# Zero rows loaded by DMA, and GRU recurrence, output projection and spectral transform merged into one block with a token-contiguous gate product

## The chip, the cores and the metric

The kernel runs on one core of a Trainium2 chip. The metric is the device time of one execution in microseconds. All data are float32.

## What is computed

The reference takes x of shape (16, 16, 16, 96), that is 16 images of 16 by 16 tokens with 96 channels, through four layers, each with a residual:

```python
p = layernorm(x) @ w_in + b_in                      # layer 0: 3x3 depthwise convolution, four exponential
local = depthwise_conv3x3(p)                        # averages, projection, then a GELU MLP
mixed = 0.25 * (lr + rl + tb + bt) + local
x = x + (layernorm(mixed) @ w_out + b_out); x = x + mlp(x)
x = x + window_attention(layernorm(x)); x = x + mlp(x)   # layer 1
x_inner, z = split(layernorm(x) @ w_in.T)           # layer 2: four GRU chains over the 256 tokens
y = silu(fwd(x_inner) + bwd(x_inner)) * silu(z)     # the gate product
x = x + y @ w_out.T
s = rfft2(layernorm(x)); o = block_mlp(s)           # layer 3: spectral mixing, then an MLP
x = x + irfft2(o); x = x + mlp(layernorm(x))
```

The four GRU chains (two GRUs, two directions each) are serial over 256 tokens. In the program `silu` is a sigmoid (ACT) times its argument, so the gate product has four factors.

## The kernel before, in words

The program is a chain of blocks; inside one block every engine has its own instruction list and engines meet through semaphores, and all engines meet at a block's end. Tokens of one image lie on 128 partitions in two halves, so `x` is (128, 32 tiles, 96). SBUF buffers `arena`, `scratch` and `work` are reused by all blocks. Matrices with 96 contracted rows are padded to 128 partitions, with a bias row (row 96) and zeros below; the zeros have to be written by somebody.

- **Start and convolution** (L206 to L400). POOL fills `scratch` with zeros (L228). DVE takes the statistics of the 32 tiles (L237). In the second block DVE finishes the layer norm (`finish_stats_vector`, L102 to L112, with one square root on ACT), writes the normalised rows (L315), PE transposes them (L375), ACT copies them out (L347), DVE writes seven shifted copies (L323 to L329), and PE convolves (L387, L389). Before the first convolution PE waits for `taps_ready`: POOL multiplies `conv_k` by `conv_in` into `conv_w` (L293, L296), and then POOL clears rows 96 to 127 of eight buffers (L301) and sets two rows of ones (L303, L304). SP issues all weight loads in one list, and stops in the middle of it until POOL has cleared (`padding_clear`).
- **Projection of layer 0, MLP `m0`, attention, MLP `m1`**. `mlp()` is one function: layer norm, filler matmuls on PE (`keep_clock`, L85), transposes (L583), first matrix (L590), GELU on ACT, second matrix (L599), residual on DVE. POOL adds the bias to `x` (L520). `m0` and `m1` have an `aside` that POOL runs first: `clear_values` clears 768 columns of `arena` on 128 partitions (L607), `clear_spectrum` 6912 columns on 32 partitions (L846).
- **GRU preparation** (L858 to L920). POOL clears `work` and `scratch` whole (L858, L859). DVE normalises, PE multiplies the input matrices together (L902) and transposes (L912), ACT places the result as `x_norm_t` (L889).
- **Recurrence** (L969 to L1139). 256 steps. Each step runs PE, ACT (L1083, L1085, L1088) and DVE (L1124, L1131, L1133, L1135) in turn; POOL keeps the states (L983 to L990). The gate product lies in `y_gate`, indexed (half, token, image), images innermost. In the first half of the steps DVE writes the gate part into it every other step (`gate_product`, L1113, 64 times). In the second half, from step 136 on and every other step, POOL multiplies `y_gate` by the state (`gate_by_state`, L975), and DVE then by the sigmoid of the state (`y_product`, L1119). There are 60 such pairs inside the steps and 4 behind them. In DVE's list `y_product` stands between L1124 and L1131.
- **Output projection** (L1145 to L1172), its own block: for each image PE multiplies 128 tokens of `y_gate` by `gru_out` (four matmuls, L1156), DVE adds to `x` (L1167) and takes statistics (L1172). A token of one image is 16 elements from the next.
- **Transform** (L1186 to L1225), its own block: statistics, then per image rows (DVE, L1213), DFT (PE, L1252), placing (ACT, L1236), negation (DVE, L1219), at last one addition (L1225). POOL clears the pads of three weight buffers and of `o_freq` (L1191, L1192). SP loads the mixing bias eight times with 16-fold repetition (L1198).
- **Mixing, inverse transform, MLP `m3`** (L1284 on). `m3` has no `aside`.

What sets the order on an engine is the order in which its list is written, nothing else.

Of the kernel before, what the change touches and what calls it, by code (L numbers as in the profile page):

```python
# [20 lines left out]
TOK = SIDE * SIDE  # L21
# [98 lines left out]

def build(nc, A):
    ctx = ExitStack()
    with ctx:
# [3 lines left out]
        def sem(name):  # L127
# [7 lines left out]
        state_sum, y_gate = (arena[0:C, q * 2 * TOK * IMAGES:(q + 1) * 2 * TOK * IMAGES].rearrange("p (q t b) -> p q t b", q=2, b=IMAGES)  # L135
                           for q in range(2))
# [7 lines left out]
        x_norm_t = sb("x_norm_t", [P, TOK, IMAGES])  # L144

# [31 lines left out]
        stats = Stats(sb, "stats")  # L177
        x_rows = sb("x_rows", [P, 2, 4 * C])
# [20 lines left out]
        padding_clear = sem("padding_clear")  # L199
# [6 lines left out]
        with nc.Block() as block:  # L206
# [24 lines left out]
            def _(dve):  # L231
                dve.memset(proj_w[:, :, :], 0.0).then_inc(padding_clear, 1)
# [14 lines left out]
        with nc.Block() as block:  # L247
            @block.sync
            def _(sp):
                load(sp, "out", conv_out[0:C, :, :], A["L0_conv_w_out"].rearrange("(k p) c -> p k c", p=C))  # L250
                load(sp, "out", conv_out[C:C + 1, 0, :], A["L0_conv_b_out"])
                load(sp, "out", x[:, :, :], A["x_win"])
# [7 lines left out]
                load(sp, "attn", qkv_w[0:C, :], A["L1_conv_qkv_w"])  # L260
                sp.wait_ge(padding_clear, 9)
                load(sp, "attn", qkv_w[C:C + 1, :], A["L1_conv_qkv_b"])
# [12 lines left out]
                load(sp, "gru", gru_z[0:C, :, :], A["gru_z"].rearrange("p (k c) -> p k c", k=2))  # L275
# [3 lines left out]
                load(sp, "gru", gru_wx[C:C + 1, :, :], A["gru_bih"])  # L279
                load(sp, "gru", gru_wh[0:C, :, :], A["gru_whh"].rearrange("j p g -> p j g"))  # L280
                load(sp, "gru", gru_wh[C:C + 1, :, :], A["gru_bhh"])
                load(sp, "mix", dft[:, :, :], A["dft"])
                load(sp, "mix", idft[0:C, :, :, :], A["idft"])
                load(sp, "mix", block_mask[:, :], A["block_mask"])
                load(sp, "mix", mix_w[:, :, :, :], A["mix_w"])
                sp.wait_ge(loaded["out"], counts["out"])

            @block.gpsimd
            def _(pool):
                pool.wait_ge(loaded["conv"], counts["conv"])  # L290
                pool.wait_ge(loaded["taps"], counts["taps"])

                pool.tensor_tensor(conv_w[:, 0:6, :].rearrange("p (a r) i -> p a r i", r=3),  # L293
                                   conv_k[:, 0:6, :].rearrange("p (a r) i -> p a r i", r=3),
                                   conv_in[:, 0:2, None, :].broadcast_to([P, 2, 3, INNER]), ALU.mult)
                pool.tensor_tensor(conv_w[0:PIXEL_ROWS, 6, :], conv_k[0:PIXEL_ROWS, 6, :], conv_in[0:PIXEL_ROWS, 2, :],  # L296
                                   ALU.mult).then_inc(taps_ready, 1)
                pool.wait_ge(taps_ready, 1)
# [3 lines left out]
                pool.wait_ge(padding_clear, 9)  # L302
                pool.memset(h_cols[C:C + 1, :, :], 1.0)  # L303
                pool.memset(x_norm_t[C:C + 1, :, :], 1.0)  # L304

            @block.vector
            def _(dve):
                finish_stats_vector(dve, stats, C, s_sum, s_var, s_dev)

                def step(k, odd, live):  # L310
                    if live(0):
# [5 lines left out]
                        op.then_inc(rows_ready, 1)  # L317
                    if live(1):
# [47 lines left out]
            def _(pe):  # L366
                keep_clock(pe, bank[7], zeros, 2)

                def step(k, odd, live):
# [7 lines left out]
                    if live(2):  # L377
                        i, j = k - 2, odd
                        if k == 2:
                            pe.wait_ge(taps_ready, 1)  # L380
                        pe.wait_ge(shifts_ready, i + 1)
# [107 lines left out]
        def mlp(name, layer, src, g_col, b_col, next_loads, out=None, aside=None):  # L489
# [8 lines left out]
            with nc.Block() as block:  # L498
                @block.sync
                def _(sp):  # L500
                    for kind in next_loads:
# [9 lines left out]
                def _(pool):  # L511
                    if aside is not None:
                        aside(pool).then_inc(aside_done, 1)
                        pool.wait_ge(aside_done, 1)

# [89 lines left out]
        def clear_values(pool):  # L605

            return pool.memset(v_exp[:, :, :], 0.0)  # L607
# [236 lines left out]
        def clear_spectrum(pool):  # L844

            return pool.memset(spec_all[C:P, :], 0.0)  # L846
# [6 lines left out]
        T_BANKS = (bank[0], bank[1], bank[6], bank[7])  # L853
        with nc.Block() as block:
# [69 lines left out]
        cols_n = CHAINS * IMAGES  # L924
        stride = BANK // cols_n
        natural = "p (c b) -> p c b"
        h_t = work[:, :, 0:cols_n].rearrange("p j (c b) -> p j c b", b=IMAGES)
# [547 lines left out]
```

## Time and profile before

| | |
|---|---|
| median of 3 runs (lowest, highest) | 1131.88 us (1130.5, 1133.6) |
| the profiled execution, and its span | 1134.27 us, 1132.5 us |
| busy PE, DVE, ACT, POOL | 1012.8, 631.6, 488.9, 346.4 us |
| mean granted TensorE clock | 0.97 |

### The profile page before, as it was taken

The numbers are of one execution on the slowest core, as the hardware profiler recorded it, in microseconds if no ns is written. First come the engines' busy times: TensorE is split into PE (matmuls) and PEld (weight loads), VectorE is DVE, ScalarE is ACT, GpSimd is POOL, SyncE is SP. The second block draws the span as 40 slices with busy tenths as digits, with TensorE's granted clock in tenths as the row PEclk, the third lists the DMA queues.
The fourth block names the chain that finished last, engine by engine and source line by source line (L and its number), as shares of the span: only waits on it lengthen the run. The fifth ranks groups of instructions, "written<-read, shape, count | busy, mean of one in ns | idle before, by whom it ended". The sixth has DMA issues, their size and how long they took to land. (4 is left out here: it accounts for less than half of the span.)

```text
span 1132.5 us, 48586 instructions
## 1 busy us (share of the span) xinstructions
PE 1012.8 (89%) x21310; PEld 735.7 (65%) x21310; DVE 631.6 (56%) x2172; ACT 488.9 (43%) x1518; POOL 346.4 (31%) x728
## 2 busy tenths in 40 slices
PE   2999999888888697899999999999999998887898
PEld 0999877566666475666666666666666666854556
DVE  8444563489998635444444444444554545368641
ACT  0122355377777453544444344344444444034253
POOL 7000011278888512111111111233333333124320
PEclk9999999999999898799999999999999999579999
DMA  6500000000000000000000000000000000041101
GB/s 206 136 1 1 1 1 1 2 2 2 2 3 2 1 1 1 3 5 4 5 4 4 5 4 5 4 5 5 4 5 4 4 5 5 1 63 33 33 15 42
DMA packets 13489, 17.87 MB, mean 16 GB/s; under 512 B 8873, under 2 KB 11676, under 8 KB 12926
## 3 DMA queue, kind: packets, MB, share of 16 engines
q1 hardware_dynamic: 12522, 12.49, 4.6%
q8 instruction: 168, 2.75, 1.0%
q10 hardware_dynamic: 756, 2.28, 0.5%
q14 instruction: 43, 0.35, 0.1%
HBM read 11.42 MB, written 1.57 MB: 11 GB/s over the span
## 5 line engine op out<-in xcount | busy, mean ns | idle before, releaser
L1010 PE MATMUL bank<-gru_wx,x_norm_t 128*16 128x96 f32 x4096 | 154.6, 248 | 0.0
L1124 DVE TENSOR_TENSOR scratch<-scratch,bank 128x96 f32<-128x96 f32 x256 | 65.1, 254 | 140.8 <-ACT scratch L1083 139.5
L1083 ACT ACTIVATE scratch<-bank 128x96 f32<-128x96 f32 x256 | 64.3, 251 | 176.4 <-PE bank L1016 176.4
L1016 PE MATMUL bank<-gru_wh,scratch 128*16 128x96 f32 x4096 | 135.9, 250 | 1.2 <-DVE scratch L1131 0.6
L1016 PE MATMUL bank<-gru_wh,work 128*16 128x96 f32 x4096 | 136.1, 249 | 0.2 <-issue 0.2
L1016 PEld LDWEIGHTS bank<-gru_wh,scratch 128*16 128x16 f32 x4096 | 74.5, 95 | 61.9 <-DVE scratch L1131 58.9
L1131 DVE TENSOR_TENSOR scratch<-bank,work 96x64 f32<-96x64 f32 x256 | 56.5, 221 | 95.0 <-PE bank L1062 95.0
L1056 PE MATMUL bank<-pick,scratch 128*32 128x64 f32 x1536 | 80.5, 231 | 27.5 <-DVE scratch L1124 18.2
L1056 PEld LDWEIGHTS bank<-pick,scratch 128*32 128x32 f32 x1536 | 39.3, 108 | 92.4 <-DVE scratch L1124 92.2
L1010 PEld LDWEIGHTS bank<-gru_wx,x_norm_t 128*16 128x16 f32 x4096 | 95.9, 97 | 0.1
L983 POOL COPY arena<-work 96x32 f32<-96x32 f32 x128 | 26.6, 208 | 223.9 <-DVE work L1135 223.9
L1016 PEld LDWEIGHTS bank<-gru_wh,work 128*16 128x16 f32 x4096 | 77.3, 96 | 25.9 <-issue 0.4
L1088 ACT ACTIVATE scratch<-bank 96x64 f32<-96x64 f32 x256 | 56.3, 220 | 80.9 <-PE bank L1056 80.9
L989 POOL TENSOR_TENSOR arena<-arena,work 96x32 f32<-96x32 f32 x128 | 31.8, 249 | 165.9 <-DVE work L1135 165.9
L1085 ACT ACTIVATE scratch<-bank 128x96 f32<-128x96 f32 x256 | 64.3, 251 | 38.2 <-PE bank L1016 2.2
L387 PE MATMUL bank<-conv_w,scratch 128*128 128x192 f32 x384 | 70.1, 334 | 10.3 <-DVE scratch L329 10.3
L1062 PE MATMUL bank<-pick,scratch 128*32 128x64 f32 x1536 | 74.4, 220 | 0.1
L599 PEld LDWEIGHTS bank<-mlp_w,scratch 128*128 128x128 f32 x576 | 67.7, 192 | 10.0 <-issue 10.0
L387 PEld LDWEIGHTS bank<-conv_w,scratch 128*128 128x128 f32 x384 | 64.8, 196 | 10.7 <-issue 10.7
L590 PE MATMUL bank<-h_cols,mlp_w 96*128 96x512 f32 x144 | 67.3, 604 | 0.0
L599 PE MATMUL bank<-mlp_w,scratch 128*128 128x96 f32 x576 | 67.2, 274 | 0.0
L542 DVE TENSOR_TENSOR x<-bank,x 128x384 f32<-128x384 f32 x24 | 13.4, 558 | 93.8 <-PE bank L599 93.8
(163 smaller groups left out, 2042.9 us busy)
## 6 DMA issues: line engine op xcount, KB each, us to landing
arena<-in_mix_b SPq DMA_DIRECT2D x8, 216.0 KB, 8.9
arena<-arena SPq DMA_DIRECT2D x36, 48.0 KB
arena<-in_x_nat ACTq DMA_DIRECT2D x4, 384.0 KB, 4.9
x<-in_x_win SPq DMA_DIRECT2D x1, 1536.0 KB
out_x<-x SPq DMA_DIRECT2D x8, 192.0 KB, 1.9
mix_w<-in_mix_w SPq DMA_DIRECT2D x1, 1296.0 KB, 11.9
gru_wih<-in_gru_wih SPq DMA_DIRECT2D x2, 432.0 KB
conv_k<-in_conv_k ACTq DMA_DIRECT2D x1, 672.0 KB, 7.5
```

The lines of the kernel that those rows point to most:

```text
L387: pe.matmul(acc, beside[:, j, t // 3, :, :].rearrange("p r c -> p (r c)")[:, first:first + P], conv_w[:, t, :], start=(t == 0), stop=False)
L590: pe.matmul(H_BANK[q][:, :], mlp_w1[:, layer, q * P:(q + 1) * P], h_cols[0:C, j, :], start=True, stop=True).then_inc(up_done, 1)
L599: op = pe.matmul(acc, hidden[:, j, q, h * P:(h + 1) * P], mlp_w2[:, layer, q, :], start=(q == 0), stop=(q == HK - 1))
L1010: pe.matmul(out[32 * c:32 * c + IMAGES, :], x_norm_t[:, s if c < 2 else TOK - 1 - s, :], gru_wx[:, c, gate * C:(gate + 1) * C], start=True ...
L1016: op = pe.matmul(out[32 * c:32 * c + IMAGES, :], state[:, c, :], gru_wh[:, c, gate * C:(gate + 1) * C], start=start, stop=stop, skip_group ...
L1056: op = pe.matmul(PRE[turn // stride][rows_q, t, :, :], gated[:, rows_q], pick[:, :], start=False, stop=True, skip_group_check=True)
L1062: op = pe.matmul(ZT[rows_q, :, :], update[:, rows_q], pick[:, :], start=True, stop=True)
L1083: act.activation(reset, R_PS, ACT.Sigmoid).then_inc(factors_ready, 1)
L1085: act.activation(update, Z_PS, ACT.Sigmoid).then_inc(update_ready, 1)
L1088: act.activation(cand, PRE[turn // stride][:, turn % stride, :, :], ACT.Tanh, scale=-1.0).then_inc(cand_ready, 1)
L1124: dve.tensor_tensor(gated, reset, N_PS, ALU.mult).then_inc(gated_ready, 1)
L1131: dve.tensor_tensor(kept[0:C, :, :], ZT, h_t[0:C, odd, :, :], ALU.mult).then_inc(parts_ready, 1)
```

## The change

Every fill of pad rows is gone from POOL's list except the two small ones that hold state. Rows below 96 of the weights now come with the weights themselves (the host adds the zero rows to the arrays), and the remaining pads are filled by SP's DMAs from two constant arrays, `ones_row` and `blank`. The product for `conv_w` is DVE's, between the rows of image 1 and the first shifted copies. Recurrence, projection and transform are one block: the projection of image k and the DFT of image k-6 alternate on PE, and statistics are finished for teams of four images. `y_gate` is indexed (half, image, token), tokens innermost. The mixing bias is loaded once, on 8 rows, and a matrix `spread` repeats it in the matmul. The gates of the recurrence move to other columns of `scratch` and `work`, so that the pads there can be cleared during the recurrence.

```diff
-        state_sum, y_gate = (arena[0:C, ...].rearrange("p (q t b) -> p q t b", q=2, b=IMAGES) for q in range(2))
+        state_sum = arena[0:C, 0:2 * TOK * IMAGES].rearrange("p (q t b) -> p q t b", q=2, b=IMAGES)
+        y_gate = arena[0:C, 2 * TOK * IMAGES:4 * TOK * IMAGES].rearrange("p (q b t) -> p q t b", q=2, b=IMAGES)
...
+                act.preload_act_table(ACT.Sqrt)
...
-                sp.wait_ge(padding_clear, 9)
+                load(sp, "out", h_cols[C:P, :, :], A["ones_row"][:, 0:2 * BANK].rearrange("p (j n) -> p j n", j=2))
+                load(sp, "attn", qkv_w[:, :], A["qkv_w"])
+                for part in range(4):
+                    load(sp, "gru", x_norm_t[C:P, part * TOK // 4:(part + 1) * TOK // 4, :], ...)
...
-            @block.gpsimd
-            def _(pool):
-                pool.tensor_tensor(conv_w[:, 0:6, :]..., conv_k..., conv_in..., ALU.mult)
-                pool.tensor_tensor(conv_w[0:PIXEL_ROWS, 6, :], ...).then_inc(taps_ready, 1)
-                for padded in (qkv_w[C:P, :], gru_wx[C:P, :, :], gru_wh[C:P, :, :], gru_z[C:P, :, :],
-                               gru_out[C:P, :, :], idft[C:P, :, :, :], h_cols[C:P, :, :], x_norm_t[C:P, :, :]):
-                    pool.memset(padded, 0.0).then_inc(padding_clear, 1)
...
+                    if k == 1:
+                        dve.wait_ge(loaded["conv"], counts["conv"])
+                        dve.tensor_tensor(conv_w[:, 0:6, :]..., conv_k..., conv_in..., ALU.mult)
+                        dve.tensor_tensor(conv_w[0:PIXEL_ROWS, 6, :], ...).then_inc(taps_ready, 1)
...
-                    if aside is not None:
-                        aside(pool).then_inc(aside_done, 1)
+                    if aside is not None:
+                        aside(sp).then_inc(aside_done, 16)
...
-        mlp("m1", 1, x, A2_G, A2_B, ("gru",), aside=clear_spectrum)
+        mlp("m1", 1, x, A2_G, A2_B, ("gru",))
...
-                pool.memset(work[:, :, :], 0.0)
-                pool.memset(scratch[:, :], 0.0)
+                pool.memset(work[:, :, first_free:first_free + cols_n], 0.0)
+                pool.memset(scratch[:, kept_at:kept_at + 2 * cols_n], 0.0)
...
+        pads = [(arena[C:P, 0:11520], 5), (scratch[C:P, 0:gates_at], 2), (work[C:P, 1, 0:first_free], 1)]
+        TEAM = 4
+        lag_rows, lag_spec = TEAM + 1, TEAM + 2
...
+                pe.wait_ge(gate_ready, TOK // 4)
+                pe.wait_ge(loaded["mix"], counts["mix"])
+                keep_clock(pe, bank[7], zeros, 5)
+                pe.wait_ge(y_ready, state_slots)
+                for k in range(IMAGES + lag_spec):
+                    if k < IMAGES:
+                        at_least(pe, added, k - 3)
+                        ...
+                    if k >= lag_spec:
+                        i = k - lag_spec
+                        pe.wait_ge(rows_ready, i + 1)
+                        at_least(pe, placed_spec, i - 1)
+                        ...
...
+            def _(sp):
+                for pad, parts in pads:
...
+                sp.wait_ge(out_done, 1)
+                sp.dma_start(mix_bias, A["mix_b"]).then_inc(bias_loaded, 16)
...
+                for k in range(IMAGES + lag_rows):
+                    if k < IMAGES:
+                        dve.wait_ge(out_done, k + 1)
...
+                        if k % TEAM == 0:
...
+                    if k >= lag_rows:
+                        i = k - lag_rows
...
+                        at_least(dve, spec_done, i - 1)
...
+                    if k > lag_rows + 1:
+                        i = k - lag_rows - 2
+                        dve.wait_ge(placed_spec, i + 1)
...
-            def _(pool):
-                for w in full_w:
-                    pool.memset(w[C:P, :, :], 0.0)
-                pool.memset(o_freq[C:P, :, :, :], 0.0)
...
-                        pe.matmul(MIX_BANK[j][:, 0:step_cols], ident[:, :], mix_out[:, ...], ...)
+                        pe.matmul(MIX_BANK[j][:, 0:step_cols], spread[:, :], mix_bias[:, ...], ...)
```

The eight pad DMAs of SP copy from `blank`. Inside the last block PE's two parts are the projection of image k and the DFT of image i; DVE adds image k to `x`, takes the statistics of image k-1, writes the rows of image k-5 and negates image k-7. `finish_group_start` and `finish_group_end` are the layer-norm finish of L102 to L112 on 8 tiles, split in two where the square root on ACT lies.

How the lists change at three places. POOL, second block on; before:

```order
L293 TENSOR_TENSOR conv_w<-conv_k,conv_in 128x1152
L296 TENSOR_TENSOR conv_w<-conv_k,conv_in 105x192
L301 MEMSET qkv_w 32x288
L301 MEMSET gru_wx 32x1152
L301 MEMSET gru_wh 32x1152
L301 MEMSET gru_z 32x192
L301 MEMSET gru_out 32x192
L301 MEMSET idft 32x768
L301 MEMSET h_cols 32x1024
L301 MEMSET x_norm_t 32x4096
L303 MEMSET h_cols 1x1024
L304 MEMSET x_norm_t 1x4096
```

And now:

```order
L252 MEMSET scratch 128x4096
L229 UNCONDITIONAL_BRANCH
L529 UNCONDITIONAL_BRANCH
L535 ISA
L535 TENSOR_TENSOR x<-x,b_rows 128x384 x8
```

POOL has nothing at all between the first fill and the bias additions of `m0`. DVE at the same place, from the reciprocal of the layer norm to the first shifted copies; before:

```order
L112 RECIPROCAL stats_rstd<-stats_tmp 128x32
L315 TENSOR_SCALAR x_rows<-arena,stats_mean,stats_rstd 128x96 x4
L323 COPY scratch<-scratch 96x16x15
L324 COPY scratch<-scratch 32x256
L325 COPY scratch<-scratch 64x256
```

And now:

```order
L112 RECIPROCAL stats_rstd<-stats_tmp 128x32
L323 TENSOR_SCALAR x_rows<-arena,stats_mean,stats_rstd 128x96 x4
L328 TENSOR_TENSOR conv_w<-conv_k,conv_in 128x1152
L331 TENSOR_TENSOR conv_w<-conv_k,conv_in 105x192
L338 COPY scratch<-scratch 96x16x15
```

The two products stand ahead of the copies that the first convolution waits for. DVE behind the recurrence, from the projection's additions to the first rows of the transform; before:

```order
L1167 TENSOR_TENSOR x<-bank,x 128x192
L1172 BN_STATS stats_raw<-x 128x6 x4
L1145 UNCONDITIONAL_BRANCH
L1202 UNCONDITIONAL_BRANCH
L102 TENSOR_TENSOR stats_tmp<-stats_raw 128x32
L103 TENSOR_TENSOR stats_mean<-stats_raw 128x32
L104 TENSOR_TENSOR stats_tmp<-stats_raw 128x32
L106 TENSOR_SCALAR stats_mean<-stats_mean 128x32
L107 SCALAR_TENSOR_TENSOR stats_tmp<-stats_tmp 128x32
L108 TENSOR_SCALAR stats_tmp<-stats_tmp 128x32
L110 TENSOR_TENSOR stats_tmp<-stats_tmp 128x32
L112 RECIPROCAL stats_rstd<-stats_tmp 128x32
```

And now:

```order
L1229 BN_STATS stats_raw<-x 128x6 x2
L125 TENSOR_TENSOR stats_tmp<-stats_raw 128x8
L126 TENSOR_TENSOR stats_mean<-stats_raw 128x8
L127 TENSOR_TENSOR stats_tmp<-stats_raw 128x8
L129 SCALAR_TENSOR_TENSOR stats_tmp<-stats_tmp 128x8
L130 TENSOR_SCALAR stats_tmp<-stats_tmp 128x8
L131 TENSOR_SCALAR stats_mean<-stats_mean 128x8
L133 TENSOR_TENSOR stats_tmp<-stats_tmp 128x8
L1224 TENSOR_TENSOR x<-bank,x 128x192
L1229 BN_STATS stats_raw<-x 128x6 x2
L138 RECIPROCAL stats_rstd<-stats_tmp 128x8
L1245 TENSOR_SCALAR x_rows<-x,stats_mean,stats_rstd 128x96 x2
```

The block's end (the two branches) is gone, and the first rows of the transform follow the sixth addition (five images and one more) instead of the sixteenth.

## Rows read from the trace of the kernel before

**Rows 1.** The page, part 1: busy us (share of the span) x instructions

```profile
PE 1012.8 (89%) x21310; PEld 735.7 (65%) x21310; DVE 631.6 (56%) x2172; ACT 488.9 (43%) x1518; POOL 346.4 (31%) x728
```

**Rows 2.** Timeline of DVE, start of the convolution; columns: start us, duration us

```profile
10.89 2.48 DVE L106 TENSOR_SCALAR stats_mean<-stats_mean 128x32 f32<-128x32 f32 x1
...
18.97 3.58 DVE L326 COPY scratch<-scratch 64x240 f32<-64x240 f32 x1
...
28.86 0.28 DVE L326 COPY scratch<-scratch 64x240 f32<-64x240 f32 x1
```

**Rows 3.** Timeline of POOL, the last fill of the same block

```profile
23.39 3.63 POOL L304 MEMSET x_norm_t<- 1x4096 f32 x1
```

**Rows 4.** Source L106, its 8 executions: ns min/median/max

```profile
L106 DVE TENSOR_SCALAR stats_mean<-stats_mean x8: 181/555/5930, 10.9 to 1080.3; 128x32 f32<-128x32 f32 x8
```

**Rows 5.** Timeline of PE, start of the convolution

```profile
10.39 3.75 PE L85 MATMUL bank<-zeros 128*128 128x512 f32 x4 [10.39 <-PEq L206]
15.50 0.66 PE L375 MATMUL bank<-ident,x_rows 128*96 128x128 f32 x2 [1.36 <-DVE x_rows L315]
...
27.59 4.18 PE L387 MATMUL bank<-conv_w,scratch 128*128 128x192 f32 x12 [10.32 <-DVE scratch L329]
```

**Rows 6.** Timeline of DVE, then PE, start of the MLP `m3`

```profile
1079.75 0.21 DVE L102 TENSOR_TENSOR stats_tmp<-stats_raw 128x32 f32<-128x32 f32 x1 [0.30 <-PEq L1284]
...
1081.53 5.98 DVE L534 TENSOR_SCALAR x_rows<-arena,stats_mean,stats_rstd 128x96 f32<-128x96 f32 x16
...
1084.76 2.74 PE L590 MATMUL bank<-h_cols,mlp_w 96*128 96x512 f32 x6
```

**Rows 7.** Timeline of PE, start of the MLP `m1`

```profile
381.28 4.43 PE L85 MATMUL bank<-zeros 128*128 128x512 f32 x6 [0.90 <-PEq L639]
...
391.77 4.24 PE L590 MATMUL bank<-h_cols,mlp_w 96*128 96x512 f32 x6
395.85 0.60 PE L583 MATMUL bank<-ident,x_rows 128*96 128x128 f32 x4
```

**Rows 8.** Timeline of PE, then ACT, preparation of the GRU

```profile
439.62 4.09 PE L902 MATMUL bank<-gru_wih,gru_in 96*96 96x288 f32 x16 [1.67 <-PEq L498]
...
448.33 11.31 ACT L889 ACTIVATE x_norm_t<-bank,cols 96x128 f32<-96x128 f32 x32 [1.75 <-PE bank L912]
```

**Rows 9.** Timeline of PE behind the recurrence: projection, DFT

```profile
967.78 28.10 PE L1156 MATMUL bank<-gru_out,arena 96*128 96x96 f32 x128 [4.14 <-PEq L969]
...
1005.43 17.65 PE L1252 MATMUL bank<-dft,x_rows 128*96 128x288 f32 x60 [1.88 <-DVE x_rows L1213]
```

**Rows 10.** Timeline of DVE, the same stretch, one image each, and the last instruction

```profile
973.33 0.36 DVE L1167 TENSOR_TENSOR x<-bank,x 128x192 f32<-128x192 f32 x1 [1.05 <-PE bank L1156]
973.60 0.41 DVE L1172 BATCH_NORM_STATS2 stats_raw<-x 128x6 f32<-128x96 f32 x2
...
1014.61 0.57 DVE L1213 TENSOR_SCALAR x_rows<-x,stats_mean,stats_rstd 128x96 f32<-128x96 f32 x2
1015.39 0.29 DVE L1219 TENSOR_SCALAR arena<-arena 96x144 f32<-96x144 f32 x1 [0.22 <-ACT arena L1236]
...
1024.12 0.23 DVE L1225 TENSOR_SCALAR arena<-arena,stats_tmp 96x16 f32<-96x16 f32 x1
```

**Rows 11.** Windows: width, busy PE, PEld, DVE, ACT, POOL, PEclk, DMA, GB/s

```profile
136.00:140.00 4.00, 4.00 (x38) 3.95 (x38) 3.72 (x16) 3.05 (x6) 0.00 (x0) 1.00 0.00 0
968.00:972.00 4.00, 4.00 (x20) 4.00 (x20) 0.77 (x3) 0.00 (x0) 0.00 (x0) 0.53 0.00 0
```

**Rows 12.** Timeline of one recurrence step with gate product, POOL and DVE

```profile
953.17 0.45 POOL L975 TENSOR_TENSOR arena<-arena 96x128 f32<-96x128 f32 x1
...
953.73 0.29 DVE L1119 TENSOR_TENSOR arena<-arena,scratch 96x128 f32<-96x128 f32 x1 [0.27 <-POOL arena L975]
...
954.00 0.22 DVE L1131 TENSOR_TENSOR scratch<-bank,work 96x64 f32<-96x64 f32 x1
```

**Rows 13.** Source L642, POOL's copy that reads 48 bytes apart

```profile
L642 POOL COPY bias<-bias_raw x1: 1547/1547/1547, 207.7 to 207.7; 128x768 f32<-128x768 f32 x1
```

More of the change, by code:

```diff
@@ L177, in build @@
         stats = Stats(sb, "stats")
+        dc_shift = sb("dc_shift", [C, 1])
         x_rows = sb("x_rows", [P, 2, 4 * C])
@@ L1069, in _ @@
                 recurrence(pe, step, turns=2 * stride)
+                pe.wait_ge(gate_ready, TOK // 4)
[5 more added lines that the diff above has]
+                        at_least(pe, added, k - 3)
+                        for h in range(HALVES):
+                            for q in range(2):
+                                op = pe.matmul(OUT_BANK[k % 4][:, h * C:(h + 1) * C], y_gate[:, q, h * P:(h + 1) * P, k],
+                                               gru_out[0:C, q, :], start=(q == 0), stop=(q == 1))
+                        op.then_inc(out_done, 1)
+                    if k >= lag_spec:
+                        i = k - lag_spec
+                        pe.wait_ge(rows_ready, i + 1)
+                        at_least(pe, placed_spec, i - 1)
+                        for h in range(HALVES):
+                            op = pe.matmul(SP_BANK[i % 2][0:C, 0:SPEC], rows[i % 2][:, h, :], dft[:, h, :], start=(h == 0), stop=(h == 1))
+                        op.then_inc(spec_done, 1)
+            @block.sync
+            def _(sp):
+                for pad, parts in pads:
+                    width = pad.shape[1] // parts
+                    for q in range(parts):
+                        sp.dma_start(pad[:, q * width:(q + 1) * width], A["blank"][:, 0:width]).then_inc(cleared, 16)
+                sp.wait_ge(cleared, 16 * sum(parts for _, parts in pads))
+                sp.wait_ge(loaded["mix"], counts["mix"])
+                sp.wait_ge(out_done, 1)
+                sp.dma_start(mix_bias, A["mix_b"]).then_inc(bias_loaded, 16)
+                sp.wait_ge(bias_loaded, 16)
             @block.scalar
@@ L1101, in _ @@
                     state_sigmoid(slot)
+                act.preload_act_table(ACT.Sqrt)
+                for k in range(1, IMAGES + lag_spec + 1):
+                    if k <= IMAGES and k % TEAM == 0:
+                        team = k // TEAM - 1
+                        tiles = slice(team * GROUP_TILES, (team + 1) * GROUP_TILES)
+                        act.wait_ge(s_var, team + 1)
+                        act.activation(stats.tmp[:, 3, tiles], stats.tmp[:, 1, tiles], ACT.Sqrt).then_inc(s_dev, 1)
+                    if k > lag_spec:
+                        i = k - lag_spec - 1
+                        act.wait_ge(spec_done, i + 1)
+                        for q in range(2):
+                            op = act.activation(spec[:, :, 1 + q, i], SP_BANK[i % 2][0:C, q * FREQS:(q + 1) * FREQS],
+                                                ACT.Copy, scale=cols[:, F1_G:F1_G + 1])
+                        op.then_inc(placed_spec, 1)
             @block.vector
@@ L1139, in _ @@
                     y_product(slot)
[L1142 to L1163 removed]
+                dve.tensor_scalar(dc_shift[:, :], cols[:, F1_B:F1_B + 1], float(SIDE), None, ALU.mult).then_inc(shift_ready, 1)
+                for k in range(IMAGES + lag_rows):
                     if k < IMAGES:
@@ L1242, in _ @@
-            @block.tensor
-            def _(pe):
-                keep_clock(pe, bank[7], zeros)
-                def step(k, odd, live):
-                    if live(1):
-                        i, j = k - 1, 1 - odd
-                        pe.wait_ge(rows_ready, i + 1)
-                        at_least(pe, placed, i - 1)
-                        for h in range(HALVES):
-                            op = pe.matmul(SP_BANK[j][0:C, 0:SPEC], rows[j][:, h, :], dft[:, h, :], start=(h == 0), stop=(h == 1))
-                        op.then_inc(spec_done, 1)
-                pipeline(pe, IMAGES, 2, step)
+                    if k > lag_rows + 1:
+                        i = k - lag_rows - 2
+                        dve.wait_ge(placed_spec, i + 1)
+                        dve.tensor_scalar(spec[:, :, 0, i], spec[:, :, 2, i], -1.0, None, ALU.mult)
@@ L1261, in build @@
+                for i in range(IMAGES - 2, IMAGES):
+                    dve.wait_ge(placed_spec, i + 1)
+                    dve.tensor_scalar(spec[:, :, 0, i], spec[:, :, 2, i], -1.0, None, ALU.mult)
+                dve.wait_ge(placed_spec, IMAGES)
+                dve.wait_ge(shift_ready, 1)
+                dve.tensor_scalar(spec[:, 0, 1, :], spec[:, 0, 1, :], dc_shift[:, :], None, ALU.add)
         steps = FREQS // FSTEP
```

198 lines of the change are left out of this document (87 added, 111 removed).

## The prediction

> **What bounds the kernel now.** I read the page first: PE is busy 89% of the span and POOL 31% [rows 1], so what counts is where PE stands still or runs slowly, and who keeps it waiting. Then I went through the timelines of each engine, block by block, for the four places where PE idles.
>
> At the start of the convolution PE waits 10.32 us for the last of DVE's seven shifted copies [rows 5]. One of these copies takes 3.58 us, and the same copy of the next image 0.28 [rows 2]. What differs is POOL, which is filling pads until 27.02 [rows 3]. The layer-norm instruction L106 shows the same: 181 ns when POOL is idle, up to 5930 when POOL fills [rows 4]. So POOL's fills cost nothing on POOL and several microseconds each on DVE. Such a fill stands at the start of the convolution, of `m1`, of the GRU preparation and of the transform; that of `m0` is 768 columns and lies under PE's filler.
>
> Behind the recurrence the projection takes 28.10 us and PE is busy all the time [rows 9], but at a granted clock of 0.50 to 0.53 [rows 11], the lower level of 1.2 GHz; PE had idled 4.14 us before it [rows 9]. The projection of layer 0 (filler ahead, 97 rows instead of 96) shows 1.00 [rows 11]. The transform waits until the projection has ended, and ends at 1024.35 [rows 10].
>
> The recurrence itself, some 500 us, is a serial chain, and the change touches it at one place only, the gate product.
>
> **Part 1, start of the convolution.** Before, the first convolution begins at 27.59 [rows 5]. Without POOL's product and fills the layer-norm finish needs what `m3` shows, 1.78 us from the first instruction to the rows [rows 6], so rows begin at 12.2. PE's filler runs to 10.39 + 3.75 = 14.14 [rows 5] and is now the later one; from there the transposes and the copy-out need about 1.3 us, so DVE may start its copies at 15.4. Its own new work, 1152 + 192 columns for `conv_w`, is put at about 1.1 ns a column from the 3.63 us of a 4096-column fill as the floor (0.89 ns) and L1167's 0.36 us for 192 columns as the ceiling (1.9 ns) [rows 3, 10]: 1.5 us, between 12.2 + 1.1 and 14.8, ahead of the copies and hidden. Seven copies at 0.29 [rows 2] end at 17.5, and the convolution starts at 17.6. PE is the bound from there to the block's end, so this is **-10.0 us**. If the products were not hidden, it would be -8.5; if the first passes also ran at full clock (4.18 us for twelve is the slow rate), -11.5.
>
> **Part 2, `m1`.** The rows are no longer late: 381.28 + 1.78 = 383.1. The filler then ends last, at 385.71 [rows 7], the transposes and copy-out take 1.4 more, and the first matrix starts at 387.1 instead of 391.77. As PE does not idle in between, I take it at full clock, 2.6 us to the next transposes instead of 4.1 [rows 6, 7]: 389.8 instead of 395.85. **-6.0**, with -4.6 if the clock falls anyway.
>
> **Part 3, GRU preparation.** The two whole fills shrink to 128 columns each. PE's products of the input matrices end at 443.71 [rows 8]; rows are ready before. ACT, busy without a gap for 11.31 us, sets the end, and starts 0.7 us behind PE, at 444.4 instead of 448.33 [rows 8]: **-4.0**, more only if the clock also returns before the recurrence (-5.5).
>
> **Part 4, projection and transform.** Filler of ten records: four took 3.75 us at the slow level [rows 5], so ten take 4.7 at the full one and cover the 4.14 us for which PE idled [rows 9]. The projection starts at about 968.2, 0.4 later. At full clock one image takes half of 28.10/16, that is 0.88 us, and a DFT 1.1 (60 records in 17.65, of which the first are slow) [rows 9]. DVE does 0.36 + 0.41 + 0.57 + 0.29 per image [rows 10] and a quarter of a layer-norm finish, at most 1.78/4 [rows 6]: about 2.0 with overlaps, as much as PE's 1.98. The two wait for each other in turn, so I take 2.1 per image where both parts run.
> - Turns 0 to 6 up to the first DFT: the sixth projection is done at 973.5, but DVE needs the first team's finish, then the rows: 975.9.
> - Turns 7 to 15, with both parts: 9 x 2.1, to 994.8.
> - The last six DFTs, with the last team's finish in between, and the last placing and negation: 10.2, to 1005.
>
> Against 1024.35 this is **-19.3**. Bounds: PE alone at full clock, 968.2 + 16 x 1.98 + 1, gives 1000.9 or -23.4; all at the lower level, 968.2 + 16 x 3.96 + 1, gives 1032.6 or +8.2. The pads that POOL filled here (until 1005) and SP's repeated bias loads no longer stand in the way; the new pad DMAs lie in the 500 us of the recurrence on an idle queue, and nobody waits for them. The bias matmul keeps its 192 columns. If the DMA cover were gone, mixing would have to wait for 2 MB; nothing suggests it.
>
> **Part 5, the recurrence.** DVE's `y_product` starts when POOL's L975 has ended, and L1131 starts as it ends, at 954.00 [rows 12]: no slack. L1131 is the step's chain. In the new layout L975 reads and writes `y_gate` 1024 bytes apart. No row shows that for POOL; the nearest is a copy that reads 48 bytes apart, 1547 ns for 768 columns or 2.0 ns each [rows 13], against 0.89 for a fill [rows 3]. So 1.1 ns more for each of 128 columns, 0.14 us, on 60 steps: **+8.5**. Ends: 0 if 0.45 us is not bound by access; +17 if writing pays the same. I take the middle, since only the read has a row. For DVE, L1219 reads and writes 192 bytes apart and moves 144 columns in 0.29 us [rows 10], while L1119 moves 128 contiguous ones in 0.29 [rows 12]: no surcharge taken. In the first half, the product on DVE has room ahead of L1131 and costs nothing.
>
> A rule speaks against this part: the Trainium skill ("Advanced Engine Details and Errata", section SBUF Cachelines) says that SBUF is read in lines of 16 bytes and that an access to a new line each time pays a penalty. By it, DVE would pay as POOL does; L1219's 0.29 us does not bear this out, though its stride is smaller.
>
> **Sum.** -10.0 - 6.0 - 4.0 - 19.3 + 8.5 = -30.8 against the profiled execution's 1134.27 (span 1132.5 and 1.8 around it), so 1103.5. The median of the three runs is 2.4 lower; against it I forecast 1131.9 - 30.8 = **1101 us**.
>
> **Rivals.**
> - *No price for the stride* (20%): L975's 0.45 us is mostly a fixed cost. Then -39.3: 1092.6. For it: 3.5 ns a column is far above a fill's 0.89.
> - *DVE pays too* (10%): L1119 doubles, 0.29 x 60 = 17.4 more, 1118. Against it: L1219.
> - *The clock falls in the tail* (8%): PE idles about 2 us ahead of the first DFT, the clock drops as it did in the 4.14 us before the projection, and stays at 0.5. Then +8.2 instead of -19.3: 1128.6, a change of 0.3%. For it: the 28.10 us at 0.50 with PE always busy. Against it: the DFT ran at the full clock before with more gaps, and the projection of layer 0 holds 1.00. The Trainium skill ("TensorE: Matmul & The Clock Gate", section What's actually happening) says that activity releases the throttle; by that a fallen clock would return by itself and cost little. The 28.10 us at the lower level speak against it.
> - *Slower* (3%): L975 and L1119 together grow so much that the recurrence loses more than the rest gains. The rest is -39.3, so it decides at 39.3/60 = 0.65 us a step: L975 from 0.45 to 1.1. At 0.75 a step: 1131.9 - 39.3 + 45 = 1137.6. For it: zero slack [rows 12] and unseen 1024-byte strides. Against it: it needs 4.6 times the surcharge of rows 13.
> - *The fills were not the cause* (4%): DVE's slow instructions stay slow beside the DMAs. Then only part 4 and 5 remain, -10.8: 1121. Against it: L106 in `m3` with POOL idle, 181 ns [rows 4, 6].
>
> **Numbers.** Forecast 55%, rivals as given. A measurement of this kernel can tell about 0.3% (3.4 us) from no change. Faster 0.93, the same 0.04 (half of the fallen clock), slower 0.03. The range of 1089 to 1117 takes in the missing stride price with a tail of -23, and most of the case in which DVE pays; it leaves out the fallen clock, the slower case and the fills' rival.
>
> **What would show it.** The first convolution at 17 to 19 us; L106 at 0.18 to 0.25 us in all blocks; the first matrix of `m1` near 387 minus the 10 gained; a granted clock of 1.00 through the projection; the last negation about 37 us behind the last recurrence step; L975 between 0.5 and 0.7 us and steps with a gate product 0.14 us longer than those without. Wrong would be: a clock of 0.5 there, an L975 above 0.8, or a DVE that stays slow while POOL is idle.

## The result, and the profile after

The changed kernel takes **1115.3 us** (median of 4 runs, 1113.6 to 1115.9) against 1132.45 for the kernel before in the same comparison: a ratio of 0.985, 95% interval 0.983 to 0.987. That is 17.1 us less; 30.8 less were forecast. The profiled span falls from 1132.5 to 1113.8 us. By stages, from the two timelines (the marks are the starts of the first convolution, the second transposes of `m1`, the first gated product of the recurrence, DVE's last new state, the last instruction of the transform and the first of `m3`):

| stage | before | after | difference | forecast |
|---|---|---|---|---|
| start of the convolution | 27.59 | 17.39 | -10.2 | -10.0 |
| from there to the second transposes of `m1` | 368.26 | 361.25 | -7.0 | -6.0 |
| rest of `m1`, GRU preparation | 68.49 | 65.82 | -2.7 | -4.0 |
| recurrence | 499.75 | 508.86 | +9.1 | +8.5 |
| projection and transform | 60.03 | 40.76 | -19.3 | -19.3 |
| mixing and inverse transform | 55.63 | 66.80 | **+11.2** | 0 |

Four stages came out within 1 us of their forecast, the GRU preparation missed by 1.3, and a sixth, to which the prediction gave one sentence, lost 11 us. Two of the near ones turned out to be near for other reasons than those given, as the experiments show.

Timeline of DVE in the changed kernel, start of the convolution (columns: start us, duration us):

```profile
10.93 0.18 DVE L106 TENSOR_SCALAR stats_mean<-stats_mean 128x32 f32<-128x32 f32 x1
...
13.17 1.35 DVE L328 TENSOR_TENSOR conv_w<-conv_k,conv_in 128x1152 f32<-128x1152 f32 x1
14.44 0.35 DVE L331 TENSOR_TENSOR conv_w<-conv_k,conv_in 105x192 f32<-105x192 f32 x1
15.21 0.28 DVE L338 COPY scratch<-scratch 96x240 f32<-96x240 f32 x1 [0.42 <-ACT scratch L362]
...
16.11 0.28 DVE L341 COPY scratch<-scratch 64x240 f32<-64x240 f32 x1
...
16.98 0.27 DVE L344 COPY scratch<-scratch 32x225 f32<-32x225 f32 x1
```

L106, 2.48 us before [rows 2], takes 0.18; the slow copy of 3.58 (now L341) takes 0.28 like its neighbours; the two products (1.70 us) lie ahead of the copies, whose wait is for ACT. All executions of L106 by source:

```profile
L106 DVE TENSOR_SCALAR stats_mean<-stats_mean x7: 181/181/181, 10.9 to 1061.6; 128x32 f32<-128x32 f32 x7
```

Before, these ranged from 181 to 5930 ns [rows 4]. Timeline of PE at the three places of rows 5, 7 and 8:

```profile
17.39 3.75 PE L403 MATMUL bank<-conv_w,scratch 128*128 128x192 f32 x12 [2.59 <-DVE scratch L344]
...
376.07 2.74 PE L605 MATMUL bank<-h_cols,mlp_w 96*128 96x512 f32 x6
378.64 0.60 PE L598 MATMUL bank<-ident,x_rows 128*96 128x128 f32 x4
...
422.42 5.78 PE L917 MATMUL bank<-gru_wih,gru_in 96*96 96x288 f32 x16 [1.67 <-PEq L514]
```

In `m1` the first matrices run at the full rate, 2.74 us instead of 4.24 [rows 7]. In the GRU preparation L917 took 5.78 instead of 4.09 [rows 8], at a granted clock of 0.57 in the window 424 to 428: here 1.7 us of the gain were lost.

PE from the end of the recurrence through the start of mixing, the same kernel (in a PE row, `8*128` stands for the rows and columns of the stationary operand, the weights, and `8x192` behind it for the rows and columns of the moving one; x2 are two records, so one matmul):

```profile
952.80 4.56 PE L85 MATMUL bank<-zeros 128*128 128x512 f32 x10
957.28 6.49 PE L1111 MATMUL bank<-gru_out,arena 96*128 96x96 f32 x56
964.99 1.21 PE L1119 MATMUL bank<-dft,x_rows 128*96 128x288 f32 x4 [1.22 <-DVE x_rows L1245]
966.03 1.03 PE L1111 MATMUL bank<-gru_out,arena 96*128 96x96 f32 x8
...
994.60 2.81 PE L85 MATMUL bank<-zeros 128*128 128x512 f32 x6 [1.57 <-PEq L1000]
999.06 0.59 PE L1320 MATMUL bank<-x_norm_t,spread 8*128 8x192 f32 x2 [1.65 <-DVE scratch L1269]
...
1003.00 1.00 PE L1320 MATMUL bank<-x_norm_t,spread 8*128 8x192 f32 x2
1003.93 1.51 PE L1327 MATMUL bank<-work 128*32 128x96 f32 x32
```

The filler reaches up to the projection, and the first seven images take 6.49 us, 0.93 each, against 28.10/16 = 1.76 before [rows 9]. The last three rows show the loss: from the third step of mixing on, the bias matmul takes 1.00 us instead of 0.59 and the block matmuls behind it 1.51 instead of 0.87. The windows of that stretch (width, PE's busy time, granted clock, DMA share, GB/s):

```profile
996.00:1000.00 4.00, 2.35 (x26) 1.00 0.00 0
1000.00:1004.00 4.00, 3.71 (x64) 0.61 0.11 29
1004.00:1008.00 4.00, 4.00 (x67) 0.50 0.20 48
...
1036.00:1040.00 4.00, 4.00 (x56) 0.50 0.15 38
...
1048.00:1052.00 4.00, 4.00 (x14) 1.00 0.02 4
```

The clock is at its lower level, 1.2 GHz, for 40 us, with PE busy all the time, and returns in the inverse transform, which begins at 1040.97 and whose matmuls have 384 columns. Before the change it was 1.00 throughout mixing, as PE's window there shows:

```profile
1028.00:1076.00 48.00, 38.80 (x656) 1.00 0.16 39
```

### The profile page after: what moved, and what is told of

Its sections match the earlier page's. It is cut to its first block and busy times, and to the rows that moved or that the text cites. A ratio compares the mean times of both kernels' runs of the same rounds, so it can differ in the third digit from the quotient of the medians.

```text
span 1113.8 us, 48591 instructions
## 1 busy us (share of the span) xinstructions
PE 1009.9 (91%) x21314; PEld 734.1 (66%) x21314; DVE 607.9 (55%) x2198; ACT 488.5 (44%) x1521; POOL 307.4 (28%) x710
## 3 DMA queue, kind: packets, MB, share of 16 engines
HBM read 13.32 MB, written 1.57 MB: 13 GB/s over the span
## 5 line engine op out<-in xcount | busy, mean ns | idle before, releaser
L535 POOL TENSOR_TENSOR x<-x,b_rows 128x384 f32<-128x384 f32 x24 | 24.1, 1002 | 247.6 <-DVE x_rows L549 247.6
```

## The experiments

Medians against the kernel before in the same comparison (1131.4 to 1131.9); stages from each profiled execution, which for e2 and e3 was the fastest of its kernel, 4 us below the median:

| run | us | recurrence | projection, transform | mixing, inverse |
|---|---|---|---|---|
| changed kernel | 1115.3 | 508.9 | 40.8 | 66.8 |
| e1: bias matmul with 128 rows | 1106.7 | 511.7 | 40.7 | 55.6 |
| e2: twice the filler ahead of mixing | 1113.8 | 509.2 | 40.7 | 62.8 |
| e3: old layout of the gate product | 1117.5 | 502.2 | 51.2 | 62.9 |
| e4: e1 and e3 | 1108.3 | 504.9 | 51.5 | 57.2 |
| e5: before, new layout alone | 1140.1 | 505.8 | 58.5 | 55.6 |
| e6: before, filler alone | 1132.6 | 497.7 | 59.2 | 57.2 |
| e12: before, layout and filler | 1128.1 | 504.2 | 46.8 | 55.6 |
| e10: changed, without that filler | 1121.9 | 508.7 | 47.0 | 66.8 |
| e7: changed, POOL's fill back in `m1` | 1122.0 | 508.9 | 40.7 | 66.5 |
| e8: e1, layout in groups of 4 images | 1109.6 | 503.7 | 53.2 | 55.6 |
| e9: e1, groups of 2 images | 1099.2 | 502.7 | 41.1 | 55.6 |
| e11: e1, DVE's product a step later | 1098.9 | 502.8 | 40.8 | 55.6 |

### Mixing: the rows of the bias matmul, or the gaps ahead of it

e1 pads the stationary operand to 128 rows with zeros and lets the moving one take all of `x_norm_t`'s rows; e2 keeps 8 rows and lengthens the filler. Between the lines shown, code is left out (`...`).

```diff
-        mix_bias = x_norm_t[0:2 * CORNERS, :, :].rearrange("p t b -> p (t b)")[:, 0:FREQS // CORNERS * C]
-        spread = sb("spread", [2 * CORNERS, P])
+        bias_rows = x_norm_t[:, :, :].rearrange("p t b -> p (t b)")[:, 0:FREQS // CORNERS * C]
+        mix_bias = bias_rows[0:2 * CORNERS, :]
+        spread = sb("spread", [P, P])
...
-                        pe.matmul(MIX_BANK[j][:, 0:step_cols], spread[:, :], mix_bias[:, bass.ds(i * step_cols, step_cols)],
+                        pe.matmul(MIX_BANK[j][:, 0:step_cols], spread[:, :], bias_rows[:, bass.ds(i * step_cols, step_cols)],
...
-    spread = np.repeat(np.eye(2 * CORNERS), IMAGES, axis=1)
+    spread = np.repeat(np.eye(P)[:, 0:2 * CORNERS], IMAGES, axis=1)
```

```diff
-                keep_clock(pe, bank[7], zeros)
+                keep_clock(pe, bank[7], zeros, 6)
```

> The changed kernel, with the bias matmul of mixing padded from 8 rows to 128 (120 rows of zeros in the stationary operand; the result is the same). Theory A, few rows bring the clock down: granted clock 1.00 through mixing, the bias matmul 0.59 us and the 32 block matmuls 0.87 as before the change, mixing and inverse transform 55 us instead of 66.5, total 1104. Theory B, the gaps ahead of mixing bring it down and the rows do nothing: the clock is again 0.61 and then 0.50 from the second step on, 66.5 us, total 1115.

> The changed kernel with 8 rows, and twice the filler ahead of mixing (6 instead of 3, 5.6 us instead of 2.8, so that PE doesn't idle for 1.65 us before the first bias matmul, which begins about 1.1 us later). Theory A (few rows): the clock falls to 0.50 behind the filler, total 1115 to 1116. Theory B (gaps): the clock stays at 1.00 in mixing, total 1105.

e1 took 1106.7 us (ratio 0.977, 0.974 to 0.979), 8.6 less than the changed kernel, and mixing is back at 55.6. (The stage gains 11.2; the profiled recurrence is 2.8 longer, all of it in the first half of the steps, and no run shows why.) Its timeline of PE, then a window:

```profile
1006.04 0.59 PE L1321 MATMUL bank<-x_norm_t,spread 128*128 128x192 f32 x2
1006.57 0.87 PE L1328 MATMUL bank<-scratch,work 128*32 128x96 f32 x32
```

```profile
1004.00:1008.00 4.00, 4.00 (x107) 1.00 0.22 54
```

The gaps ahead of mixing (1.56 and 1.65 us, against 1.57 and 1.65) were the same as in the changed kernel, and so is the number of columns; only the rows differ, and the clock stays at 1.00 to the end of the program. e2 took 1113.8 (ratio 0.984, 0.981 to 0.986; single runs 1109.7 to 1114.7). In the profiled execution, the fastest, its filler removed the second gap, the clock held for the first eight steps, and fell behind a wait of 1.28 us for POOL. Timeline of PE and windows of e2:

```profile
1009.49 0.87 PE L1327 MATMUL bank<-scratch,work 128*32 128x96 f32 x32
1011.64 0.80 PE L1320 MATMUL bank<-x_norm_t,spread 8*128 8x192 f32 x2 [1.28 <-POOL work L1269]
1012.38 1.51 PE L1327 MATMUL bank<-work 128*32 128x96 f32 x32
```

```profile
1008.00:1012.00 4.00, 2.43 (x68) 0.99 0.21 53
1012.00:1016.00 4.00, 4.00 (x68) 0.50 0.15 37
```

The same wait of 1.28 us stands in the kernels with 128 rows. Timeline of PE in e9, which has e1's rows and is described below:

```profile
1006.32 0.69 PE L1321 MATMUL bank<-x_norm_t,spread 128*128 128x192 f32 x2 [1.28 <-POOL work L1270]
1006.94 1.51 PE L1328 MATMUL bank<-work 128*32 128x96 f32 x32
...
1010.46 0.59 PE L1321 MATMUL bank<-x_norm_t,spread 128*128 128x192 f32 x2
1010.98 0.87 PE L1328 MATMUL bank<-scratch,work 128*32 128x96 f32 x32
```

Here too the clock fell, but it was back two steps later. So both theories have a part. A wait went before a fall in e2 and in e9; what differs is the return. In the five profiled kernels with 8 rows the clock stayed down until the inverse transform, for 27 to 44 us (in e3 from its second fall on; the first was over within two steps). With 128 rows it didn't fall in mixing (e1, e8, e11, e12, the kernel before), or was back within two steps (e5, e6, e9), or fell in the last step (e4, and e6 a second time). The five profiled kernels with 8 rows (the changed one, e2, e3, e7, e10) need 62.8 to 66.8 us for mixing and inverse transform; of the five with 128 rows on the same base (e1, e4, e8, e9, e11) four need 55.6, and e4 57.2. The Trainium skill ("TensorE: Matmul & The Clock Gate", section What's actually happening) says that activity releases the throttle. The 40 us of unbroken matmuls at 0.50 don't agree with it as it stands. Between the changed kernel and e1, the rows of one matmul in 17 made the difference; by what path they act on the clock, no run shows.

### Projection: the clock, or the layout

e3 takes the layout back, e5 and e6 make each half of the edit in the kernel before, e12 both, and e10 leaves the filler out of the changed kernel. e4 is e3 with e1.

```diff
-        y_gate = arena[0:C, 2 * TOK * IMAGES:4 * TOK * IMAGES].rearrange("p (q b t) -> p q t b", q=2, b=IMAGES)
+        y_gate = arena[0:C, 2 * TOK * IMAGES:4 * TOK * IMAGES].rearrange("p (q t b) -> p q t b", q=2, b=IMAGES)
```

```diff
                 recurrence(pe, step, turns=2 * stride)
+                pe.wait_ge(gate_ready, TOK // 4)
+                keep_clock(pe, bank[7], zeros, 5)
```

> The changed kernel with the gate product laid out as before (images innermost), so that the recurrence reads and writes it in rows of 64 bytes and the projection's weights are read 64 bytes apart, as before the change. Theory: the recurrence is back at 499.8 us (9.1 less: POOL's product 0.45 us, DVE's 0.29), and the projection, with the filler ahead, holds the clock of 1.00; total 1106. Rival: the layout was what kept the projection at 0.50 before, so projection and transform take some 10 us more, the total is 1115 or above.

> Both edits, 128 rows in the bias matmul and the old layout of the gate product. If both theories hold (few rows bring the clock down; the layout is worth nothing to the projection): 1115.3 - 11.4 - 9.1 = 1095. If only the layout pays 1106, if only the rows 1104, if neither 1115.

e3 took 1117.5 (0.988, 0.985 to 0.990) and e4 1108.3 (0.978, 0.976 to 0.981): the theory of e3 fell and its rival held. The recurrence gained 7 us and the projection with the transform lost 10.4; of e4's two theories only the one on the rows paid, 9.2 us against e3. Timeline of PE and windows of e3:

```profile
948.15 12.31 PE L1111 MATMUL bank<-gru_out,arena 96*128 96x96 f32 x56
...
972.88 1.77 PE L1111 MATMUL bank<-gru_out,arena 96*128 96x96 f32 x8
```

```profile
956.00:960.00 4.00, 4.00 (x20) 0.50 0.00 0
...
972.00:976.00 4.00, 4.00 (x21) 1.00 0.00 0
```

The first seven images take 12.31/7 = 1.76 us each, though the clock falls from 1.00 to 0.50 in their midst (at 953.4), and one image by itself takes 1.77 at 1.00. With weights 64 bytes apart the clock made no difference. That asked for the two halves by themselves.

> The kernel before with one thing changed, the gate product laid out by tokens. The recurrence loses 7 to 9 us. Theory L, the projection was slow because its weights are read 64 bytes apart (in the run with the old layout an image takes 1.77 us at a granted clock of 1.00 and 1.76 at 0.50): without any filler it now takes 0.93 us per image, some 15 us instead of 28.1; total 1132 + 8 - 13 = 1127. Theory C, as the prediction had it, the clock of 0.50 made it slow and only the filler mends that: the projection takes 28 us again, total 1140.

> The kernel before with one thing changed, the five filler matmuls between the recurrence and the projection. Theory C (clock): the projection runs at 1.00 in some 14 us, total 1118. Theory L (layout): it takes 28 us whatever the clock, total 1132, no change.

> The kernel before with filler and layout together and nothing else. Alone the layout made it 8.3 us slower and the filler did nothing. If they are needed together, an image takes 0.93 us at a clock of 1.00 and the projection 15 us instead of 28: total 1132 + 8 - 13 = 1127. If something else of the change is needed as well (one block, finishing in teams), the projection stays near 28 and the total at 1140.

> The changed kernel without the five filler matmuls ahead of the projection. Theory, filler and layout are needed together: PE idles some 4 us, the clock falls to 0.50, an image takes 1.72 us as in the kernel before with the new layout alone, and tail and total are 6 to 20 us longer, 1121 to 1135. Rival, the layout alone lets the clock return in the first images: 1115 to 1118.

PE's projection in e5, e6 and e12, one fence each:

```profile
974.58 27.60 PE L1156 MATMUL bank<-gru_out,arena 96*128 96x96 f32 x128 [4.63 <-PEq L969]
```

```profile
962.91 4.56 PE L85 MATMUL bank<-zeros 128*128 128x512 f32 x10
967.77 28.10 PE L1159 MATMUL bank<-gru_out,arena 96*128 96x96 f32 x128 [0.30 <-PEq L969]
```

```profile
973.51 14.50 PE L1159 MATMUL bank<-gru_out,arena 96*128 96x96 f32 x128 [0.30 <-PEq L969]
```

The layout alone leaves 27.60 us, since PE idled 4.63 us and ran at 0.50; the filler alone leaves 28.10, since there strided weights set the pace. Theory C had the time of e5 right and theory L that of e6, and each failed on the other run; layout and filler together halve the projection, as was expected of e12: 14.50. In time: layout alone 1140.1 (1.008, 1.006 to 1.010, 8.3 us longer), filler alone 1132.6 (1.001, 1.000 to 1.002), both 1128.1 (0.997, 0.996 to 0.999). The rest of the tail's gain, 46.8 to 40.8, comes with what else the change does there (one block, the finish by teams, no fills and bias loads); no run takes these apart. In e10 (1121.9, 0.992, 0.989 to 0.993) the clock fell to 0.50 and the seven first images took 12.24 us, but it came back behind the first DFTs, so only 6.2 us of the tail were lost. e6 shows one more thing, in its windows of PE:

```profile
964.00:968.00 4.00, 3.70 (x10) 1.00 0.00 0
968.00:972.00 4.00, 4.00 (x20) 0.83 0.00 0
972.00:976.00 4.00, 4.00 (x20) 0.50 0.00 0
```

The clock fell behind the filler, with strided weights and PE idle for no more than 0.30 us. So with such weights the clock falls without a long gap ahead of it, and the 4.14 us of rows 9 need not have caused the 0.50 of rows 11.

### POOL's fill in `m1`

```diff
                 def _(pool):
+                    if name == "m1":
+                        pool.memset(spec_all[C:P, :], 0.0).then_inc(aside_done, 1)
+                        pool.wait_ge(aside_done, 1)
```

> The changed kernel with POOL's fill of the spectrum's pad put back at the start of m1 (the pad is filled by DMA later all the same). Theory: L106 of DVE is as slow there as before the change (up to 5.9 us instead of 0.18), m1 loses 6 to 7 us, total 1122. Rival: the fill was hidden, 1115.

e7 took 1122.0 (0.990, 0.988 to 0.993), 6.7 more. POOL, then DVE, in e7:

```profile
370.73 5.85 POOL L532 MEMSET arena<- 32x6912 f32 x1 [5.66 <-POOLq L659]
```

```profile
371.27 5.35 DVE L106 TENSOR_SCALAR stats_mean<-stats_mean 128x32 f32<-128x32 f32 x1
```

L106 ends as the fill does. In `m1` the fill was the cause, and the rival of a hidden fill is out. At the start of the convolution and in the GRU preparation no run puts the fills back; L106 at 181 ns in all seven executions of the changed kernel points the same way.

### Layouts and an order that keep both gains

e8 and e9 put 4 or 2 images side by side inside the layout by tokens; e11 leaves the layout and moves DVE's product. All have the 128 rows. Of the edits the layout line of e9 and the order in e11 are shown:

```diff
-        y_gate = arena[0:C, 2 * TOK * IMAGES:4 * TOK * IMAGES].rearrange("p (q b t) -> p q t b", q=2, b=IMAGES)
+        y_gate = arena[0:C, 2 * TOK * IMAGES:4 * TOK * IMAGES].rearrange("p (q g t b) -> p q t g b", q=2, g=IMAGES // 2, b=2)
```

```diff
-                    if s and state_slot(s - 1):
-                        y_product(state_slot(s - 1))
+                    if s > 1 and state_slot(s - 2):
+                        y_product(state_slot(s - 2))
```

> The kernel with the bias matmul of 128 rows, and a layout of the gate product between the two: four images side by side (16 bytes), then the tokens, then the four groups of images. The recurrence reads and writes pieces of 16 bytes, the projection's weights lie 16 bytes apart. If the projection's price grows with the stride up to 64 bytes, an image takes 0.93 to 1.2 us, and the recurrence gets back most of its 7 us: 1101. If 16 bytes already cost what 64 do, the projection is at 1.77: 1108 to 1110.

> As the run with groups of four, with two images side by side (8 bytes). With four, the recurrence lost nothing (POOL 0.45 us, DVE 0.29) and the projection took 1.88 us per image at the full clock. If the projection pays for any weights that don't lie side by side, it takes 1.8 us again, 1109; if its price follows the lines of 16 bytes that it touches, half of it, some 1.4 us per image and a total near 1103, unless the recurrence now pays (POOL above 0.5 us).

> The changed kernel with 128 rows in the bias matmul, and DVE's second gate product one step later, so that it never waits for POOL's. Theory: in a step with a product DVE waited 0.34 us for POOL and began the step's chain 0.11 us late; POOL's surcharge now costs nothing and DVE's fits in ahead of the chain: steps of 1.95 us throughout, recurrence about 6.6 us shorter, total 1100. Rival, DVE's longer product holds up the chain by itself: 1106.

POOL's and DVE's product in e9, groups by line (busy us, mean ns of one, idle before):

```profile
L1007 POOL TENSOR_TENSOR arena<-arena 96x128 f32<-96x128 f32 x58 | 26.3, 453 | 0.0
L1198 DVE TENSOR_TENSOR arena<-arena,scratch 96x128 f32<-96x128 f32 x57 | 16.5, 290 | 15.2 <-POOL arena L1007 15.2
```

In the changed kernel:

```profile
L1006 POOL TENSOR_TENSOR arena<-arena 96x128 f32<-96x128 f32 x56 | 29.8, 533 | 0.0
L1197 DVE TENSOR_TENSOR arena<-arena,scratch 96x128 f32<-96x128 f32 x56 | 22.5, 402 | 19.5 <-POOL arena L1006 19.5
```

Pieces of 8 bytes cost the recurrence nothing (453 and 290 ns, as before the change), and the projection takes 1.07 us per image in place of 1.03, the first seven 6.72 us. With pieces of 16 bytes (e8) the two products take 451 and 288 ns, but an image takes 1.88 us at a granted clock of 1.00, no better than at 64 bytes. e9 took **1099.2** (0.972, 0.970 to 0.974), e8 1109.6 (0.980, 0.978 to 0.982). The Trainium skill ("Advanced Engine Details and Errata", section SBUF Cachelines) says that lines are 16 bytes and that at least two hits on a line are needed to absorb the latency. The weights agree: one per line 1.88 us, two 1.07, four 1.03. POOL and DVE agree too: 533 and 402 ns with one element per line, 453 and 290 with two.

In e11 DVE no longer waits for POOL, as its timeline shows:

```profile
921.81 0.25 DVE L1203 TENSOR_TENSOR scratch<-scratch,bank 128x96 f32<-128x96 f32 x1 [0.54 <-ACT scratch L1147]
921.98 0.40 DVE L1198 TENSOR_TENSOR arena<-arena,scratch 96x128 f32<-96x128 f32 x1
922.60 0.22 DVE L1210 TENSOR_TENSOR scratch<-bank,work 96x64 f32<-96x64 f32 x1 [0.22 <-PE bank L1094]
```

The product still takes 0.40 us, but it ends 0.22 us before the step's chain goes on, and steps with a product last 1.94 us like the others, instead of 2.06. e11 took **1098.9** (0.972, 0.969 to 0.974), the fastest with e9; the two together were not tried.

## Why the prediction was right and where it was wrong

**Right in sign and range, 14 us too hopeful.** That 1115.3 lies inside 1089 to 1117, by 1.7 us, is luck: the range was drawn for a stride price and for a DVE that pays (a rival whose own sum, 1118, it left out), and most of the 14 us come from mixing, which it put at nothing. By its own steps:

- *Part 1* held: -10.2 for -10.0, by the copies and L106.
- *Part 2* held, 1 us small: -7.0, with the clock full in the first matrices. e7 shows the fill as its cause.
- *Part 3* was mis-sized: -2.7 for -4.0. L917 took 5.78 us at a fallen clock here, in e9 and in e11; in e2 and e3, the same code up to there, 4.09, and the stage is 1.7 to 1.9 us shorter. The term depends on the execution.
- *Part 4* gave the right number with half the cause. "The clock" was to be mended by the filler. The step that failed is the reading of rows 9 and 11: 28.10 us at 0.50 was taken as an effect of the clock alone. Weights 64 bytes apart at either clock and weights side by side at half clock both take 1.72 to 1.77 us per image, so the trace of before could not tell one from the other, and the layout, which was costed for the recurrence only, was the other half of the remedy. Both halves were in the change, so the sum held, by luck.
- *Part 5* also came out right (+9.1 for +8.5) by luck, from other terms. POOL's product grew by 0.08 us, not 0.14. "No surcharge taken" for DVE failed: L1119's 0.289 became 0.402, the row taken as proof (L1219, 192 bytes apart) notwithstanding; L1219 has one operand in SBUF and L1119 two, so the rows were not alike. Of these 0.19 us, 0.12 reached the step (2.06 instead of 1.94), on 59 steps 7.1 us. "DVE pays too" was a rival at 17.4 us; 60 times 0.113 is 6.8, two fifths of that.
- *Pads by DMA*: "nobody waits for them" is doubtful. In every kernel with these DMAs the third step of the recurrence lasts 5.9 to 7.2 us instead of 1.94, while 2.06 MB go through the queues; PE stands still there for 4.08 us in the changed kernel, with no releaser in the profile. In e5, e6, e12 and the kernel before, without the DMAs, the longest step is 2.2 to 2.7. Queue 8 of the trace, which carries instructions, brings 16 KB about every 4 us in the kernel before; here such a piece lands at 452.37, after the burst's last packet (451.54), and PE goes on 1.27 us later. In all ten kernels with these DMAs PE goes on 1.2 to 1.5 us after such a landing at the burst's end. So a load of instructions held up by the burst is the likely cause; no run spread the DMAs to show it. The 4.7 us of that step and the 7.1 of the products are more than the 9.1 of the stage: in the profiled run before, the first step lasted 2.67 us and steps 65 to 128 took 126.0 us in place of 124.0, for reasons not followed up.
- *Mixing*, the largest miss: "The bias matmul keeps its 192 columns" looked at its columns and not at its rows, 128 before and 8 now, and took the clock there for given. This step failed: the granted clock fell to 0.50 for 44 us, the stage grew by 11.2, and e1, with 128 rows, gave them back. With that repaired the kernel stands at 1106.7, and 1101 was forecast.

PE's stop in the third step, from the timeline of PE in the changed kernel:

```profile
453.64 0.35 PE L1041 MATMUL bank<-gru_wx,x_norm_t 128*16 128x96 f32 x3 [4.08 <-issue]
```

The rivals: no price for the stride and a slower kernel are out by POOL's 533 ns and the result; the fallen clock came, but in mixing and not in the tail; the fills' rival is out by e7 and by L106.

## What to carry to other kernels

When a stretch runs at the lower clock, ask whether something else would hold it to the same pace, and test each remedy by itself: here either one alone did nothing or made things slower. When a matmul is made smaller in rows, its columns and, at the same clock, its own cost stay (0.59 us with 8 rows and with 128), but read the granted clock of the stretch afterwards: 120 rows of zeros saved 9 us. When a layout serves two users, two elements side by side may content both, and an operation that became longer can be free if it starts one step later.

## What was not expected of the hardware

- With a matmul's weights 16 bytes apart an image of the projection takes 1.88 us and 64 bytes apart 1.77, at a granted clock of 1.00; 8 bytes apart 1.07 and side by side 1.03.
- PE, busy for 40 us, stayed at a granted clock of 0.50 when one matmul in 17 had 8 rows and the others 128; with 128 rows throughout it stayed at 1.00 in e1 through gaps of 1.65 us, and in e9 was back two steps after a fall.
- POOL's and DVE's products of 128 columns, at single elements 1024 bytes apart, took 533 and 402 ns, in pieces of 8 bytes 453 and 290.
- 2.06 MB of DMA in about 10 us went with a stop of PE of 4.08 us without a releaser, which ended 1.27 us after 16 KB of instructions had landed.
